# Similarity attention with key tiles in pairs on halves of the TensorE array

## The diff under test

Tiles are taken in pairs (eight pairs and a single one, `STEPS_S` = 9 steps per chunk). `ft` holds the features twice, on partitions 0 to 63 and 64 to 127; the first tile of a pair computes its scores on the upper 64 rows of the array, the second on the lower. In the attention the first tile writes partitions 0 to 63 of the accumulating bank (columns 0 to 63 of the array), the second partitions 64 to 127. The column of ones is gone: VectorE adds the exponentials of all tiles into `sums`, whose 128 partitions are added at the end by a matmul with `ones`. ScalarE copies a chunk's result to `halves`, and the two halves are added at the end by a matmul with `both`, two identities one above the other, in place of the transposes. The accumulating bank is doubled (4 and 5), the five chunks are written out instead of looped, and the exponentials have 3 x 2 buffers.

```diff
-        ft = sb("ft", [S, KT * 128])
-        ftok = sb("ftok", [128, KT, T])
-        e = sb("exp", [128, 3, CHN])
-        att_t = sb("att_t", [T, TOK])
+        ft = sb("ft", [128, TOK])
+        ftok = sb("ftok", [128, KT, S])
+        e = sb("exp", [128, 3, 2, CHN])
+        halves = sb("halves", [128, TOK])
+        sums = sb("sums", [128, TOK])
...
             @block.tensor
+                def score(c, p):
+                    g = STEPS_S * c + p
+                    if g >= 2:
+                        pe.wait_ge(exped, g - 1)
+                    for i in range(tiles(p)):
+                        t, r = rows(p, i)
+                        ins = pe.matmul(bank[2 * (g % 2) + i][0:r, 0:CHN], ft[S * i:S * i + S, 128 * t:128 * t + r], ft[S * i:S * i + S, chunk(c)])
+                    ins.then_inc(sfull, 1)
+
+                def attend(c, p):
+                    g = STEPS_S * c + p
+                    if p == 0 and c >= 2:
+                        pe.wait_ge(ataken, c - 1)
+                    pe.wait_ge(exped, g + 1)
+                    for i in range(tiles(p)):
+                        t, r = rows(p, i)
+                        ins = pe.matmul(bank[4 + c % 2][S * i:S * i + S, 0:CHN], ftok[0:r, t, :], e[0:r, g % 3, i, :],
+                                        start=(p == 0), stop=(p == PAIRS_K - i))
+                    ins.then_inc(used, 1)
...
-                with pe.Fori(0, 5) as c:
-                    q = ft[:, bass.ds(c * CHN, CHN)]
...
-                        pe.matmul(bank[t % 3][:, 0:CHN], ft[:, 128 * t:128 * t + 128], q).then_inc(sfull, 1)
...
-                        ins = pe.matmul(bank[4][0:T, 0:CHN], ftok[:, t, :], e[:, t % 3, :], start=(t == 0), stop=(t == KT - 1))
-                    ins.then_inc(afull, 1)
-                pe.wait_ge(ataken, 6)
+                score(0, 0)
+                for g in range(STEPS_S * CHUNKS_S):
+                    if g + 1 < STEPS_S * CHUNKS_S:
+                        score(*divmod(g + 1, STEPS_S))
+                    attend(*divmod(g, STEPS_S))
...
                     for i in range(nb):
                         b = b0 + i
-                        ins = pe.transpose(bank[g][0:T, T * i:T * i + T], att_t[:, T * b:T * b + T], ident[0:T, 0:T])
+                        pe.matmul(bank[g][0:T, T * i:T * i + S], halves[:, T * b:T * b + T], both[:, :])
+                        ins = pe.matmul(bank[g][0:T, T * i + S:T * i + T], sums[:, T * b:T * b + T], ones[:, :])
                     ins.then_inc(ofull, 1)
...
             @block.scalar
-                        act.wait_ge(sfull, c * KT + t + 1)
-                        act.activation(e[:, t % 3, :], bank[t % 3][:, 0:CHN], ACT.Exp).then_inc(exped, 1)
+                        act.wait_ge(sfull, g + 1)
+                        if g >= 3:
+                            act.wait_ge(used, g - 2)
+                            act.wait_ge(summed, g - 2)
+                        for i in range(tiles(p)):
+                            t, r = rows(p, i)
+                            ins = act.activation(e[0:r, g % 3, i, :], bank[2 * (g % 2) + i][0:r, 0:CHN], ACT.Exp)
+                        ins.then_inc(exped, 1)
+                        if p == 1 and c > 0:
+                            act.wait_ge(used, STEPS_S * c)
+                            act.activation(halves[:, chunk(c - 1)], bank[4 + (c - 1) % 2][:, 0:CHN], ACT.Copy).then_inc(ataken, 1)
...
             @block.vector
+                for g, (b0, nb) in enumerate(GROUPS):
+                    dve.wait_ge(ttaken, g + 1)
+                    dve.tensor_copy(ft[S:2 * S, T * b0:T * (b0 + nb)], ft[0:S, T * b0:T * (b0 + nb)]).then_inc(doubled, 1)
...
+                        dve.wait_ge(exped, g + 1)
...
+                        elif p < PAIRS_K:
+                            link(dve.tensor_tensor(sums[:, chunk(c)], sums[:, chunk(c)], e[:, g % 3, 0, :], ALU.add))
+                            dve.tensor_tensor(sums[:, chunk(c)], sums[:, chunk(c)], e[:, g % 3, 1, :], ALU.add).then_inc(summed, 1)
...
-                    link(dve.tensor_copy(att[:, b0:b0 + nb, :].rearrange("p b t -> p (b t)"), bank[g][0:T, 0:T * nb]))
-                link(dve.reciprocal(rec[:, :], att[:, :, S]))
...
+                    link(dve.reciprocal(r, o[:, :, S]))
+                    link(dve.tensor_scalar(r, r, float(np.float32(1.0 - 0.8)), None, ALU.mult))
+                    dve.tensor_tensor(att[:, b0:b0 + nb, :], o[:, :, 0:S], grow(r, 2, S), ALU.mult).then_inc(scaled, 1)
```

More of the change, by code:

```diff
@@ L1208 @@
 CHN = TOK // 5
+PAIRS_K = KT // 2
+STEPS_S = PAIRS_K + 1
+CHUNKS_S = TOK // CHN
 def similarity_attention(nc, io, m):
@@ L1221, in similarity_attention @@
         h, xn, sq, s = (m[k] for k in ("h", "xn", "sq", "stats"))
-        ft = sb("ft", [S, KT * 128])
-        ftok = sb("ftok", [128, KT, T])
-        e = sb("exp", [128, 3, CHN])
-        att_t = sb("att_t", [T, TOK])
-        att = sb("att", [T, B, T])
+        ft = sb("ft", [128, TOK])
[3 more added lines that the diff above has]
+        sums = sb("sums", [128, TOK])
+        att = sb("att", [T, B, S])
         rec = sb("rec", [T, B])
+        both = sb("both", [128, S])
+        ones = sb("ones", [128, 1])
         bank = [ctx.enter_context(nc.psum_tensor(f"sa_bank{i}", [128, 512], F32)) for i in range(8)]
-        tfull, ttaken, ffull, ftaken, zero = sem("tfull"), sem("ttaken"), sem("ffull"), sem("ftaken"), sem("zero")
-        sfull, exped, afull, ataken, ofull, otaken = (sem(x) for x in ("sfull", "exped", "afull", "ataken", "ofull", "otaken"))
+        tfull, ttaken, doubled, ffull, ftaken, made = (sem(x) for x in ("tfull", "ttaken", "doubled", "ffull", "ftaken", "made"))
+        sfull, exped, used, summed, ataken, ofull, scaled = (sem(x) for x in (
+            "sfull", "exped", "exp_used", "exp_summed", "ataken", "ofull", "scaled"))
         n = norm_sems(ctx, nc, "sa_norm")
@@ L1233, in similarity_attention, with chunk, rows, tiles @@
         REST = TOK - 128 * (KT - 1)
+        def chunk(c):
+            return slice(CHN * c, CHN * c + CHN)
+        def rows(p, i):
+            t = 2 * p + i
+            return t, REST if t == KT - 1 else 128
+        def tiles(p):
+            return 1 if p == PAIRS_K else 2
         with nc.Block() as block:
@@ L1237, in _ @@
             def _(pool):
[L1238 to L1242, removed]
+                pool.memset(ones[:, :], 1.0).then_inc(made, 1)
             @block.tensor
             def _(pe):
+                def score(c, p):
[16 more added lines that the diff above has]
+                    ins.then_inc(used, 1)
                 pe.wait_ge(n["done"], 2)
@@ L1250, in _ @@
                     r = REST if t == KT - 1 else 128
-                    ins = pe.transpose(bank[t // 8][0:r, S * (t % 8):S * (t % 8) + S], ft[:, 128 * t:128 * t + r], ident[0:S, 0:S])
+                    ins = pe.transpose(bank[t // 8][0:r, S * (t % 8):S * (t % 8) + S], ft[0:S, 128 * t:128 * t + r], ident[0:S, 0:S])
                     if t % 8 == 7 or t == KT - 1:
                         ins.then_inc(ffull, 1)
+                pe.wait_ge(doubled, NG)
                 pe.wait_ge(ftaken, 3)
-                pe.wait_ge(zero, 2)
@@ L1275, in _ @@
-                pe.wait_ge(ataken, 6)
+                score(0, 0)
[3 more added lines that the diff above has]
+                    attend(*divmod(g, STEPS_S))
+                pe.wait_ge(ataken, CHUNKS_S)
+                pe.wait_ge(made, 2)
+                pe.wait_ge(summed, STEPS_S * CHUNKS_S)
                 for g, (b0, nb) in enumerate(GROUPS):
-                    if g == 1:
-                        pe.wait_ge(exped, 5 * KT + 1)
@@ L1287, in _ @@
                 norm_scalar(act, n, 2, xn[:, :, :], sq[:, :, :], s)
[L1288 to L1291, removed]
-                        act.wait_ge(sfull, c * KT + t + 1)
-                        act.activation(e[:, t % 3, :], bank[t % 3][:, 0:CHN], ACT.Exp).then_inc(exped, 1)
+                for g, (b0, nb) in enumerate(GROUPS):
+                    act.wait_ge(tfull, g + 1)
+                    act.activation(ft[0:S, T * b0:T * (b0 + nb)], bank[g][0:S, 0:T * nb], ACT.Copy).then_inc(ttaken, 1)
+                for c in range(CHUNKS_S):
+                    for p in range(STEPS_S):
+                        g = STEPS_S * c + p
+                        act.wait_ge(sfull, g + 1)
[9 more added lines that the diff above has]
+                            act.activation(halves[:, chunk(c - 1)], bank[4 + (c - 1) % 2][:, 0:CHN], ACT.Copy).then_inc(ataken, 1)
+                c = CHUNKS_S
+                act.wait_ge(used, STEPS_S * c)
+                act.activation(halves[:, chunk(c - 1)], bank[4 + (c - 1) % 2][:, 0:CHN], ACT.Copy).then_inc(ataken, 1)
                 norm_scalar(act, n, 3, sq[:, :, :], m["probs"][:, :, 0:S], s)
@@ L1301, in _ @@
                 norm_vector(dve, n, 2, link, xn[:, :, :], xn[:, :, :], sq[:, :, :], s, centre=False)
-                dve.wait_ge(zero, 2)
```

(31 more changed lines are left out.)

## The computation

```python
def _L1_attn_ref(feats):                      # feats = layernorm(h), 32 x 65 x 64
    f = _l2norm(feats.reshape(B * N, C))      # 2080 x 64
    scores = jnp.matmul(f, f.T) / TEMPERATURE # 2080 x 2080, TEMPERATURE = 1.0
    attn = jax.nn.softmax(scores, axis=-1)
    feats_att = jnp.matmul(attn, f)
    feats_fcm = f * W_BLEND + feats_att * (1.0 - W_BLEND)   # W_BLEND = 0.8
    return _l2norm(feats_fcm.reshape(B, N, C))
```

## The kernel as it stood

| what | value |
|---|---|
| median of 3 runs | 3140.13 us (3135.62 to 3141.29) |
| profiled execution, its own time | 3141.2 us |
| its span in the profile | 3139.4 us |
| mean granted TensorE clock over the span | 0.914 |
| PE / DVE / ACT / POOL busy | 87% / 55% / 41% / 38% of the span |
| exponential of one tile, 128x416 (L1293) | 517 ns, x85, and five loads of the function table of 1283 ns |
| copy of one chunk's result, 65x416 (L1312) | 587 ns, x5 |
| addition on VectorE of 65x2048, fp32 (L1322) | 2.29 us |
| the same engine's tensor_tensor of 65x32 (L908) | 0.19 us |

### Profiler output for the unedited kernel

The page is one execution under the profiler, slowest core; times in us unless marked ns, Lnnn a source line. Parts: engine busy times, 40 slices in busy tenths (PEclk is TensorE's granted clock), DMA queues, the critical chain, the costliest instruction groups (busy, mean ns, idle before and its releaser), DMA issues. The chain is left out here.

```text
span 3139.4 us, 64913 instructions
## 1 busy us (share of the span) xinstructions
PE 2734.2 (87%) x22923; PEld 2063.3 (66%) x23179; DVE 1724.3 (55%) x5149; ACT 1280.9 (41%) x2244; POOL 1202.2 (38%) x1072
## 2 busy tenths in 40 slices
PE   5999999999999997569924999999998989899895
PEld 3666676667665644422213888888888878888884
DVE  1342253235233434450077887887878787887742
ACT  0232232223222432122322666665565656566562
POOL 2010010001000000000017777777777777777774
PEclk9999979997999897557956999999999999999996
DMA  2100010001000000000052111112111111111111
GB/s 78 62 1 0 0 62 1 0 1 62 1 0 1 1 0 5 2 0 0 0 153 50 45 48 49 49 48 51 49 50 48 49 49 49 48 50 49 49 49 38
DMA packets 45575, 105.56 MB, mean 34 GB/s; under 512 B 22963, under 2 KB 23283, under 8 KB 44595
## 3 DMA queue, kind: packets, MB, share of 16 engines
q0 software_dynamic: 33792, 69.27, 8.7%
q1 hardware_dynamic: 11510, 32.37, 3.0%
HBM read 101.04 MB, written 0.53 MB: 32 GB/s over the span
## 5 line engine op out<-in xcount | busy, mean ns | idle before, releaser
L1995 POOL DMA_INDIRECT me_got<-in_table,me_rows x1024 | 1115.6, 1089 | 319.4 <-issue 311.5
L1684 PE MATMUL me_bank<-me_tab,me_wt 128*128 128x128 f32 x4096 | 581.5, 285 | 31.0 <-ACT me_wt L1696 29.0
L1684 PEld LDWEIGHTS me_bank<-me_tab,me_wt 128*128 128x128 f32 x4096 | 505.5, 194 | 70.3 <-issue 54.6
L1670 PE MATMUL me_bank<-me_split,me_spread 128*128 128x128 bf16 x6144 | 434.5, 221 | 56.2 <-issue 33.9
L1670 PEld LDWEIGHTS me_bank<-me_split,me_spread 128*128 128x128 bf16 x6144 | 393.0, 99 | 80.1 <-issue 14.5
L1696 ACT ACTIVATE me_wt<-me_bank 128x512 f32<-128x512 f32 x512 | 305.3, 596 | 305.3 <-remote 177.5
L1690 ACT ACTIVATE me_penalty<-me_bank,me_threshold 128x512 bf16<-128x512 f32 x512 | 351.5, 687 | 164.2 <-PE me_bank L1660 156.8
L357 POOL TENSOR_SCALAR mixw<-mixw,const 128x4608 f32<-128x4608 f32 x4 | 47.7, 11926 | 716.7 <-DMA mixw<-in_mixw 716.7
L759 DVE TENSOR_SCALAR relu<-bank 128x512 f32<-128x512 f32 x128 | 88.6, 692 | 406.7 <-PE bank L536 406.7
L536 PE MATMUL bank<-zt,const 96*128 96x512 f32 x512 | 261.9, 603 | 11.5 <-DVE mixed L719 8.1
L556 PEld LDWEIGHTS bank<-const,relu 128*128 128x128 f32 x1536 | 201.0, 191 | 92.4 <-issue 92.4
(11 more groups left out here) (312 smaller groups left out, 3861.6 us busy)
## 6 DMA issues: line engine op xcount, KB each, us to landing
mixw<-in_mixw SPq DMA_DIRECT2D x4, 4608.0 KB, 14.0
me_got<-in_table,me_rows POOLq DMA_INDIRECT x1024
me_got<-in_spread SPq DMA_DIRECT2D x1, 2048.0 KB, 7.4
const<-in_const SPq DMA_DIRECT2D x1, 658.5 KB
xin<-in_xin SPq DMA_DIRECT2D x1, 536.0 KB
me_got<-in_table,me_rows_cls POOLq DMA_INDIRECT x32, 2.6
out_h<-h SPq DMA_DIRECT2D x1, 512.0 KB, 4.4
tok_const<-in_tok_const SPq DMA_DIRECT2D x1, 194.0 KB, 2.2
```

Of the source, the lines that this page charges most:

```text
L1670: pe.matmul(bank[DS[n % 2]][:, 128 * i:128 * i + 128], spread[:, 4 * (n % BATCHES) + i, :], split[k][:, tokens(n)], start=(i == 0 and k == ...
L1684: ins = pe.matmul(o, wt[:, n % 2, 128 * i:128 * i + 128], tab[:, d, 4 * b + i, :], start=(b == 0 and i == 0), stop=(b == BATCHES - 1 and i ...
L1995: pool.indirect_dma_start(got[:, hd, j, :], None, io["table"], bass.IndirectOffsetOnAxis(rows[:, side, hd, j:j + 1], 0)).then_inc(gathered ...
```

## On the chip

Faster: a run takes 2.7% less time than it did.

The changed kernel takes 3054.86 us (median of 4 runs, 3050.58 to 3056.99), the kernel before 3140.71 us in the same comparison: a ratio of 0.9729 with a 95% interval of 0.9713 to 0.9745, 86 us faster. The spans of the two profiled executions differ by about as much, 3139.4 - 3053.9 = 85.5 us.

The account below looks back on a forecast made before the run. The prediction took TensorE's matmuls to bound the similarity loop. From 3140 us it took 38 us for the loop (171 to 133 us) and added 3 us for tail and feature doubling: 3105 us, range 3070 to 3132 us.

Parts of the forecast that it names:

- Full overlap: Similarity loop: both passes of a pair fully overlapped, the loop near 106 us and the end 3078 us; no separate chance.
- TensorE sets the pace in both loops: Similarity loop: TensorE's matmuls set the pace; ScalarE at about 1.1 us and VectorE at 1.2 us stay below the step.
- Three slots instead of four: Pairs in the loop: only one tile's second pass overlaps the other's first; a two-tile step costs 2.43 us.
- If 55 us again pass at half clock, 27 us come on top: Similarity loop: low clock adds 27 us to 106 us at full clock, giving 133 us, 38 less than before.
- Switches at 0.18 us each: Similarity loop: some 0.18 us goes at each switch between scores and attention.
- 3 us for the tail behind the loop and the doubling of the features: Behind the loop: 32 transposes become 64 two-pass matmuls, about 8 us, partly behind replaced copies; 3 us added with the doubling.
- The way to a slower kernel: Similarity loop: clock stays at 0.50 throughout, loop 212 us, end 3190 us; chance of any slower kernel 0.06.
- without overlap: Pairs in the loop: no overlap of the passes, the end near 3134 us; no separate chance.

Follow-up runs that it names:

- full_rows: The kernel before, nothing paired, with features held twice so each score matmul contracts over all 128 rows, and the exponential scaled by 0.5: 3090.30 us.
- one_half: The changed kernel with its pairing undone, both tiles of a pair on the same half of rows and columns, all else kept: 3118.56 us, ratio 0.9943.
- cols_only: The changed kernel with the pairing of the scores undone and that of the attention on column halves kept: 3179.81 us.

## Afterwards

### Why the time fell by 86 us, and where the prediction went wrong

The main cause is that the two matmuls of a pair run wholly at the same time: with the pairs undone and everything else of the change kept, the similarity loop took 139.3 us instead of 80.2 us, and 55 of these 59 us remain when both are reckoned at full clock. A lesser cause is the clock: in the old loop TensorE ran 55.1 us at granted clock 0.50, in the new one 4.4 us, and the old loop, given the full clock by some matmuls ahead of it, took 144.4 instead of 170.3 us. The loops split so (us):

| part of the loop | before | after |
|---|---|---|
| streaming of passes | 119 | 62 |
| switches between scores and attention | 25 | 16 |
| lost to the low clock | 26 | 2 |
| measured loop | 170.3 | 80.2 |

A slot is the prediction's 0.345 us from the start of one pass to the next, against 0.349 us measured in full_rows and one_half; each matmul of the loop fills two, as the 170 records for 85 matmuls on L1264 and on L1273 show. The 119 us are full_rows, the old loop with its scores on all 128 rows, where the passes started 0.35 us apart across the kinds as well as within them: 117.1 us at full clock and half of 4.0 us at the low one. The 340 passes at 0.349 us give 119 us too. The 25 are 144.4 - 119, or 0.17 us for each of the loop's 149 switches; the 26 are 170.3 - 144.4. After, 62 is worked out as 5 chunks x (8 pairs x 4 + 4) slots x 0.345 us, 2 is half of 4.4, and 16 is the rest. Tail and start of the block give 6 of the 90 us back.

The prediction was a fall of 35 us, to 3105 us, with a range of 3070 to 3132 us; 3054.9 us lies below it. Full overlap had been named, with an end of 3078 us inside the range; together with the clock's early rise it went below. Step by step:

- TensorE sets the pace in both loops: right. PE was busy without a gap, and the additional work of ScalarE (0.93 us a step) and VectorE (1.21 us) fitted into 1.75 us, close to the 1.1 and 1.2 us forecast.
- "Three slots instead of four", on the expectation that passes start in program order: wrong, and the largest miss of the sum. A step was forecast at 2.43 us and took 1.75 us. First passes of the two tiles start 7 ns apart, and the second passes follow together: two slots. The miss is 0.345 us for each of two kinds, 40 pairs: 28 us. With only the scores or only the attention paired, the loop took 107.9 and, at full clock, 105.8 us: both pairings give alike. The weight loads of a pair overlap too: they start 6 ns apart and last 0.18 us each.
- "If 55 us again pass at half clock, 27 us come on top": wrong, and a miss of about 25 us. The 55 us are what the windows of the earlier trace rows give: 34.2 us at 0.50, and 33.5 us at a mean of 0.69, of which 33.5 x 0.31 / 0.50 = 21 us lie at the low level. In the kernel after, 4.4 us passed there. The prediction carried the old loop's low time over as if it were a fixed delay. It was none: the old loop with its scores over all 128 rows, and nothing paired, had the full clock after 4.0 us, and the new loop with its pairs undone had it after 8.8 us. Why the old loop stayed low for 55.1 us was not shown. A busy engine did not suffice: TensorE ran its matmuls through those 55.1 us without a gap (55.05 us busy).
- Switches at 0.18 us each: right for every step measured (1.75 - 4 x 0.345 = 0.37 us for the two of a step with pairs, 2.44 - 6 x 0.345 = 0.37 us with the scores alone paired). What the prediction did not see is that the change of operands alone costs nothing: with both kinds on all 128 rows, in full_rows, the switches vanished. The cost is no gap in one place: in a tile of the old loop at full clock the four passes start 0.45 us (second score pass), 0.44 (first attention pass), 0.40 (second) and 0.44 us (next score) after each other, and in full_rows 0.35 us each time. Where 64 and 128 rows alternate, the first weight load at a switch starts 1 to 3 ns ahead of its own pass, after 0.60 to 0.65 us (at full clock) without a load; at none of the 149 switches of the old loop, and none of the 87 of the new one, did it run further ahead. In full_rows each load starts 0.35 us, a whole pass, ahead.
- 3 us for the tail behind the loop and the doubling of the features: 6.2 us measured. The doubling cost nothing (the way to the first score is 0.4 us shorter). The tail's matmuls took 8 us, as forecast, in the run with the attention alone paired and the full clock given ahead; in the change the clock fell to 0.50 2.2 us into them, and a batch went from 0.24 to 0.44 us.
- The way to a slower kernel, a loop wholly at clock 0.50 of about 212 us: not here, but it is real. With the attention alone paired it happened: 201.4 us, and a kernel of 3179.8 us, slower than before. The ground given for it, that TensorE does less per time, was the author's guess: no run shows that the clock goes by it.
- Two rivals' sums do not come out of the prediction's own terms: without overlap they give about 3133 us, not 3134, and for the loop wholly at the low clock 3184 us, not 3190. Neither bears on the outcome.

What failed are thus two terms of the loop's sum, forecast at 133 us and measured at 80.2 us: the three slots, where full overlap took 28 us off, and the 27 us for the low clock, of which 2 came.

### What to carry to other kernels

Matmuls that use half of the array's rows or columns can be put on opposite halves in pairs. Here each pair then cost what one matmul did (0.97 us for the scores against 0.96, 0.92 us for the attention against 0.91), and the engines behind could follow. Look at the granted clock beside the busy share: TensorE was busy all the time and sat at half clock for 55.1 us before and for 201.4 us in cols_only, where a pairing that left the 64-row passes single turned the gain into a loss (3179.8 us against 3135.9). Where matmuls alternate between 64 and 128 rows, putting both on all 128 rows is worth trying even without pairs: holding the features twice and halving the score took the old loop from 170.3 to 121.1 us.

### What the runs showed of the hardware that was not expected

- Two fp32 matmuls on different halves interleave their passes: first with first, 7 ns apart, then second with second, 6 to 7 ns apart, on row halves and on column halves, though each matmul is one call of the program and they stand one behind the other.
- The granted clock stayed at 0.50 for 55.1 us and for 201.4 us of matmuls without a gap, in which scores on 64 rows alternated with attention. It rose after 4.0 to 4.7 us where all passes ran on 128 rows or in row pairs, and after 8.8 us where four single score passes alternated with four attention passes on 128 rows. What decides it was not settled, and each of these times comes from one profiled execution. Two loops with single 64-row scores that were given the full clock ahead of their start kept it through the loop (144.4 and 105.8 us at 1.00); the one that rose after 8.8 us fell back to 0.50 for 3.4 us, with TensorE busy without a gap.
- Alternating between 64-row and 128-row passes cost about 25 us in the old loop of 144.4 us at full clock; in full_rows, with all passes on 128 rows, they follow every 0.35 us across the two kinds, each weight load one pass (0.35 us) ahead.
